# A four-layer graph network on one core: rolling two unrolled gather loops on GpSimd, with the indices copied to a fixed buffer

## The chip, the cores and the metric

The kernel runs on one core of a Trainium2 chip. The core has five engines that run side by side: TensorE (PE in the profile), VectorE (DVE), ScalarE (ACT), GpSimd (POOL) and SyncE (SP), and sixteen DMA engines that move data between device memory and on-chip memory. Each engine takes its own list of instructions in order and waits for others on semaphores. The metric is the device time of one execution in microseconds; the lower, the better.

## The reference

Four graph layers work on 100,000 nodes with 64 features each and 50,000 edges, sorted by destination. Each layer normalises its input, applies a ReLU, runs on the graph and is added to the input:

```
edge_index = jnp.stack([src, dst])
h = jnp.maximum(_layernorm(x), 0.0); x = x + _L0_gnn_ref(h, edge_index, W3, b3, W4, b4)   # two convolutions
h = jnp.maximum(_layernorm(x), 0.0); x = x + _L1_gnn_ref(h, edge_index, edge_attr, W, b, eps)
h = jnp.maximum(_layernorm(x), 0.0); x = x + _L2_gnn_ref(h, attn_w, temp, src, dst)       # 8 attention steps
h = jnp.maximum(_layernorm(x), 0.0); x = x + _L3_gnn_ref(h, src, dst)                     # 10 propagation steps
```

The two layers with steps are what this case is about:

```
for k in range(8):                                   # L2
    e = leaky_relu((h @ w_src)[src] + (h @ w_dst)[dst])
    a = _edge_softmax(e, dst, n)
    h = segment_sum(h[src] * a[:, None], dst);  th = th + h * temp[k + 1]
for step in range(10):                               # L3
    h = segment_sum((h * src_norm[:, None])[src], dst) * dst_norm[:, None]
    out = out + w[step + 1] * h
```

Each step needs, for every edge, the row of its source node, and the next step needs the rows that this one made.

## The kernel before

**Seats.** Every edge has a seat: 128 partitions by 392 columns (`COLS`). The columns are worked on in chunks of 14 (`CH`), so there are 28 chunks (`NCH`), taken in 14 pairs; chunk 2i uses buffer half 0 and chunk 2i+1 half 1. A chunk of gathered rows lies in `G[:, s]`. One gather fetches one column: 128 rows of a table, one to a partition, by 128 indices in an on-chip column. So a chunk costs 14 instructions `DMA_INDIRECT` on POOL. All gathers go through the helper `gather` (line 575) and all scatters through `scatter` (line 579), so their line tells little and their tiles tell which is which.

**Ordering the seats.** An edge whose source is no destination of any edge has nothing left after a step. A phase near the start works out for each edge after how many steps it is dead, in `LEVELS + 1` = 5 rounds (lines 680 to 705). In each round DVE makes flags and a squeezed list of the positions that still live, and then waits (line 1851) for `look_done`; POOL stores the flags to `flagtab` and gathers for each listed position the flag there. `look_at` gathers a chunk by `listI` into `got`, and `look_landed` waits until an earlier chunk in that half has landed. `short_cols`, a number known only at run time, says how many columns the list has. The pairs 1 to 13 are written out 13 times, each under its own `If`. While POOL gathers, DVE, PE and ACT work on pairs of dense tiles (`dense_pairs`, line 1850). In the profile all these arrays are the tile `X`, in whose space they lie early on.

**The steps.** The first sweep of a layer covers all columns (`sweep`, line 830), in a real loop. It copies each chunk's indices to the small fixed buffer `idxs` (line 842), waits for that copy on `pool_step`, and gathers by `idxs`. Later steps need only the columns still alive, and these are `narrow_sweep` (lines 866 to 884). It reads the width of the step (`wide_to`), and then has 14 bodies written out, one for a pair, each under its own `If`; these gather by `idxC` directly, since in written-out code the column is known. There are 7 calls in the attention layer (lines 941 to 945, the tile names `alt_d` and `even_d`) and 10 in the last layer (lines 975 to 979, `tab`, `alt_e` and `even_e`).

**What orders a step.** DVE computes on each chunk when its gathers have landed and releases its buffer (`used`). ACT stores the new rows to the other table (`raw_stored`). After the last pair `front_sums` gathers `tcar` and `FR`; DVE carries sums across partitions; POOL scatters the front row (`f_stored`); DVE makes new indices (`step_done`); and the next narrow sweep starts. In the last layer POOL also scatters 14 finished columns to `out` in each step (`early_rows`): 10 right behind the sweep, 4 behind `front_sums`. On DVE, the narrow steps are real loops of 14 turns with an `If` already (lines 2503 and 2728). There the skipped turns come first and the executed ones last; on POOL it is the other way round.

Of the kernel before, what the change touches and what calls it, by code (L numbers as in the profile page):

```python
# [3 lines left out]
def _build(nc, x, src, dst, edge_attr, W3, b3, W4, b4, W1, b1, eps, attn_w, temp, out):  # L4
# [15 lines left out]
    CH = 14  # L20
    NCH = 28
# [26 lines left out]
    with ctx:  # L48
# [21 lines left out]
        flagtab = dram("flagtab", [EP, 1])  # L70
# [11 lines left out]
        idxC = sb("idxC", [P, COLS], i32)  # L82
# [58 lines left out]
        G = sb("G", [P, 2, CH, AW])  # L141
        idxs = sb("idxs", [P, 2, CH], i32)
        look = sb("look", [P, 2, CH])
# [52 lines left out]
        def early(k, n=1):  # L196
            return flat[:, k * COLS:(k + n) * COLS]
# [5 lines left out]
        live1, qs, live, depth, flags, got, pos = (early(k) for k in range(19, 26))  # L203
        pays, steps_of = [early(26), early(27)], [early(28).bitcast(i32), early(29).bitcast(i32)]
        bit = early(30).bitcast(i32)
        list1, listI = early(31), early(33).bitcast(i32)
# [35 lines left out]
        pool_step = sem("pool_step")  # L242
# [18 lines left out]
        looked = [sem("looked0"), sem("looked1")]  # L261
# [84 lines left out]
        sp_waited, pool_waited, pe_waited = sem("sp_waited"), sem("pool_waited"), sem("pe_waited")  # L346

        def cols(t, c, n=CH):

            return t[:, ds(c * n, n)]  # L350
# [28 lines left out]
        HALF_CH = CH // 2  # L379
# [175 lines left out]
        def _(pool):  # L555
            r_step = Reached(pool, "pool_steps")
# [13 lines left out]
            def last_row(table):  # L570

                pool.reg_add(bound, zero, table.shape[0] - 1)

            def gather(to, table, index, s):
                pool.indirect_dma_start(to, None, table, bass.IndirectOffsetOnAxis(ap=index, axis=0),  # L575
                                        bounds_check=bound, oob_is_err=False).then_inc(s, 16)
# [91 lines left out]
            r_fls = Reached(pool, "pool_fls")  # L668
            r_cs = Reached(pool, "pool_cs")
            r_cr = Reached(pool, "pool_cr")  # L670

            def look_at(c, s):
                for j in range(c * CH, c * CH + CH):
                    gather(got[:, j:j + 1], flagtab, listI[:, j:j + 1], looked[s])

            def look_landed(s):
                pool.wait_ge(looked[s], r_lk[s].more(16 * CH))
                pool.sem_inc(pool_waited, 1)

            with pool.Fori(0, LEVELS + 1):  # L680
                pool.wait_ge(flags_ready, r_fl.more(1))
                pool.sem_inc(pool_waited, 1)
                pool.dma_start(flagtab.rearrange("(p j) f -> p (j f)", p=P), flags[:, :]).then_inc(flags_stored, 16)
                pool.wait_ge(counts_ready, r_cr.more(1))
                pool.sem_inc(pool_waited, 1)
                pool.dma_start(counts, cn[:, 0:1]).then_inc(counts_stored, 16)
                pool.wait_ge(counts_stored, r_cs.more(16))
                pool.sem_inc(pool_waited, 1)
                pool.dma_start(row[:, 1, 0:P], counts.rearrange("p o -> o p")).then_inc(counts_loaded, 16)
                pool.wait_ge(flags_stored, r_fls.more(16))  # L690
                pool.sem_inc(pool_waited, 1)
                pool.wait_ge(short_ready, r_sh.more(1))
                pool.sem_inc(pool_waited, 1)
                last_row(flagtab)
                short_cols = pool.value_load(shortI[0:1, 0:1], min_val=0, max_val=COLS)
                for s in (0, 1):
                    look_at(s, s)
                for i in range(1, NCH // 2):
                    with pool.If(short_cols > i * (2 * CH)):
                        for s in (0, 1):  # L700
                            look_landed(s)
                            look_at(2 * i + s, s)
                for s in (0, 1):
                    look_landed(s)
                pool.sem_inc(look_done, 1)

            r_ag = [Reached(pool, f"pool_ag{h}") for h in (0, 1)]
# [158 lines left out]
            def narrow_sweep(table, k, W, done, rest, widths=WI):  # L866

                wide_to = pool.value_load(widths[0:1, ds(k, 1)], min_val=0, max_val=COLS)
                last_row(table)
                for i in range(NCH // 2):  # L870
                    with pool.If(wide_to > i * (2 * CH)):
                        for s in (0, 1):
                            pool.wait_ge(used[s], r_used[s].reg)
                            pool.sem_inc(pool_waited, 1)
                            r_used[s].skip(1)
                            pool.wait_ge(raw_stored[s], r_raw[s].reg)
                            pool.sem_inc(pool_waited, 1)
                            r_raw[s].skip(16)
                            if i == 0 and s == 0:
                                pool.wait_ge(f_stored, r_fs.reg)  # L880
                                pool.sem_inc(pool_waited, 1)
                            for j in range(CH):
                                at = (2 * i + s) * CH + j
                                gather(G[:, s, j, 0:W], table, idxC[:, at:at + 1], rest if s == 1 and j >= HALF_CH else done[s])

            def front_sums(table, at, last, W):

# [1891 lines left out]
```

## Time and profile before

| | us |
|---|---|
| median of 3 runs (8398.11 to 8404.0) | 8399.45 |
| the profiled execution, its own time | 8399.45 |
| its span from first to last instruction | 8397.8 |
| POOL busy | 5647.6 (67%) |
| DVE busy | 5415.4 (64%) |
| PE / ACT busy | 1683.1 / 822.7 |

POOL busy does not count the short time between two gathers. Waits, register operations and branches are not counted as busy on any engine, and they have no row of their own: they show only as idle time before the next row. "issue" as a releaser means that the profile shows nothing for which the engine waited; "remote" means much the same for a wait that finds no partner. A `q` behind an engine (POOLq) is its instruction queue, the part that takes waits and branches.

### The profile page before, as it was taken

The page shows a single profiled execution, that of the slowest core. Times are in us where ns is not written, and L with a number is a line of the kernel's source. Part 1 is how long each engine was busy: PE and PEld are TensorE (multiplying, and loading weights), DVE is VectorE, ACT ScalarE, POOL GpSimd, SP SyncE. Part 2 cuts the span into 40 slices and gives each one's busy share as a digit, 9 for nine tenths or more (in the row PEclk, how much of TensorE's full clock was granted, in tenths as well). Part 3 has the DMA queues.
Part 4 walks back from the last instruction along what each step waited for, and adds up shares of the span by engine and source line. Part 5 has one row for each costly group of instructions (what it writes and reads, how often), then busy time and mean ns, then how long its engine had stood idle before and what let it go on. Part 6 is the DMA issues. An engine that isn't in the chain of part 4 may idle for free.

```text
span 8397.8 us, 62391 instructions
## 1 busy us (share of the span) xinstructions
PE 1683.1 (20%) x7784; PEld 1226.0 (15%) x7784; DVE 5415.4 (64%) x18625; ACT 822.7 (10%) x2010; POOL 5647.6 (67%) x5560
## 2 busy tenths in 40 slices
PE   5744435310355135500022101000000000000000
PEld 1233324210244024300022101000000000000000
DVE  6778868758988634367788788666556664445520
ACT  0011112100122521100000000000006000000000
POOL 6777767656777767667677573666650767777777
PEclk8755555555555555555555555555555555555555
DMA  7034324310355433933444213243323222433310
GB/s 259 0 88 97 93 63 108 74 34 9 89 130 125 100 93 96 300 84 104 123 110 111 68 46 80 50 45 46 40 33 87 46 60 51 42 43 42 39 22 19
DMA packets 1197995, 661.22 MB, mean 79 GB/s; under 512 B 1057323, under 2 KB 1070560, under 8 KB 1195204
## 3 DMA queue, kind: packets, MB, share of 16 engines
q10 hardware_dynamic: 880608, 373.78, 16.3%
q0 software_dynamic: 174720, 155.54, 12.7%
q1 hardware_dynamic: 142436, 129.95, 5.1%
q14 instruction: 225, 1.84, 0.1%
q8 instruction: 6, 0.10, 0.0%
HBM read 236.69 MB, written 425.58 MB: 79 GB/s over the span
## 4 chain that ended last, share of the span: by engine, by line
POOL 40%; DVE 26%; issue 21%; DMA 7%; ACT 3%; PE 1%; DVEq 1%; POOLq 1%; ACTq 1%; SPq 0%
POOL G L575 18%; POOL X L575 7%; DVE G L2160 5%; POOL pair L575 5%; POOL seatmap L579 5%; POOL out L579 4%; DVE st L1624 2%; ACT wide_block L1166 2%; DVE xm L1641 1%; DMA G<-tab,idxs 1%; DVE wide_block L1645 1%; POOL wide_block L575 1%; DVE xm L1654 1%; DVE G L2472 1%; DMA G<-alt_d,idxC 1%
## 5 line engine op out<-in xcount | busy, mean ns | idle before, releaser
L575 POOL DMA_INDIRECT G<-tab,idxs x1008 | 1053.5, 1045 | 362.6 <-issue 288.0
L575 POOL DMA_INDIRECT X<-flagtab,X x588 | 623.3, 1060 | 232.5 <-issue 230.7
L575 POOL DMA_INDIRECT G<-alt_e,idxC x420 | 439.0, 1045 | 145.5 <-issue 133.5
L1315 PE MATMUL TR<-w4T,shared 128*128 128x64 f32 x2356 | 490.1, 402 | 156.4 <-ACT shared L1030 156.4
L575 POOL DMA_INDIRECT pair<-lookup,idxs x392 | 421.8, 1076 | 141.9 <-issue 117.7
L1315 PEld LDWEIGHTS TR<-w4T,shared 128*128 128x128 f32 x2356 | 476.6, 313 | 249.2 <-issue 249.2
L575 POOL DMA_INDIRECT X<-in_x,dst_gat x392 | 422.5, 1078 | 124.7 <-issue 124.7
L579 POOL DMA_INDIRECT seatmap<-vals,idxs x392 | 406.3, 1036 | 140.8 <-issue 116.6
L575 POOL DMA_INDIRECT G<-alt_d,idxC x392 | 403.4, 1029 | 138.4 <-issue 132.2
L1624 DVE BATCH_NORM_STATS2 st<-xin 128x6 f32<-128x64 f32 x3136 | 419.2, 211 | 111.5 <-issue 62.7
L1332 PE MATMUL HP<-ident,tcar 128*64 128x128 f32 (+1 forms) x21 | 8.7, 415 | 2273.0 <-DVEq L1549 2262.4
L1292 PE MATMUL TR<-ident,wide_block 128*128 128x128 f32 x882 | 219.0, 424 | 754.3 <-DVEq L1691 514.5
L1012 ACT ACTIVATE lnw<-lnw,lneps 128x14 f32<-128x14 f32 (+1 forms) x340 | 104.4, 307 | 2662.5 <-DVEq L1635 2610.3
L2639 DVE TENSOR_TENSOR G<-G,chn 128x320 f32<-128x320 f32 (+2 forms) x165 | 83.0, 536 | 411.2 <-DMA G<-alt_e,idxC 203.9
L1325 PE MATMUL TR<-w1Te,hT 64*128 64x64 f32 x1568 | 182.1, 420 | 779.3 <-ACT hT L1020 779.3
L2160 DVE SCALAR_TENSOR_TENSOR G<-G,chn 128x64 f32<-128x64 f32 x1092 | 312.5, 286 | 39.1
L1332 PEld LDWEIGHTS HP<-ident,tcar 128*64 128x64 f32 (+1 forms) x21 | 3.2, 150 | 2276.3 <-issue 2276.3
L575 POOL DMA_INDIRECT G<-even_e,idxC x252 | 264.4, 1049 | 83.5 <-issue 74.1
L575 POOL DMA_INDIRECT G<-tab,idxC x252 | 261.9, 1039 | 79.7 <-issue 79.7
L579 POOL DMA_INDIRECT out<-X,dst_out x252 | 247.9, 984 | 97.6 <-issue 81.9
L1020 ACT ACTIVATE hT<-TR 128x512 f32<-128x512 f32 (+1 forms) x358 | 184.0, 537 | 1216.7 <-PE TR L1292 1182.7
L1641 DVE SCALAR_TENSOR_TENSOR xm<-lnw,xin 128x320 f32<-128x320 f32 (+1 forms) x672 | 277.1, 467 | 34.0 <-DVE lnw L1633 25.8
(526 smaller groups left out, 7721.8 us busy)
## 6 DMA issues: line engine op xcount, KB each, us to landing
tab<-wide_block ACTq DMA_DIRECT2D x294, 448.0 KB, 3.9
tab<-rowsB ACTq DMA_DIRECT2D x98, 448.0 KB, 3.9
xin<-tab SPq DMA_DIRECT2D x84, 448.0 KB
raw<-G ACTq DMA_DIRECT2D x84, 448.0 KB
xin<-in_x SPq DMA_DIRECT2D x56, 448.0 KB, 5.0
tab<-wide_block ACTq DMA_DIRECT2D x2, 12544.0 KB, 55.5
out<-shared ACTq DMA_DIRECT2D x56, 448.0 KB, 5.9
staged<-wide_block SPq DMA_DIRECT2D x20, 1120.0 KB, 5.6
```

Of the source, the lines that this page charges most:

```text
L575: pool.indirect_dma_start(to, None, table, bass.IndirectOffsetOnAxis(ap=index, axis=0), bounds_check=bound, oob_is_err=False).then_inc(s, 16)
L579: pool.indirect_dma_start(table, bass.IndirectOffsetOnAxis(ap=index, axis=0), frm, None, bounds_check=bound, oob_is_err=False).then_inc(s, 16)
L1012: nc.scalar.activation(lnw[:, 4, 0:R], lnw[:, 3, 0:R], ACT.Sqrt, bias=lneps[:, 0:1], scale=1.0 / D).then_inc(sd_ready, 1)
L1020: last = nc.scalar.activation(hT[:, a:b, :].rearrange("p a b -> p (a b)"), T[:, a * P:b * P], ACT.Copy)
L1166: last = nc.scalar.activation(rows[s][:, j, :], part[:, j, :], ACT.Relu, bias=scales[:, s, 1, j:j + 1], scale=scales[:, s, 0, j:j + 1])
L1292: last = nc.tensor.transpose(T[:, q * P:(q + 1) * P], rows[:, 2 * q:2 * q + 2, :].rearrange("p a b -> p (a b)"), ident[:, :])
L1315: last = nc.tensor.matmul(T[:, r * D:(r + 1) * D], U[:, r % 2, r // 2, :], w4T[:, :], start=True, stop=True)
L1325: last = nc.tensor.matmul(T[:, at:at + D], hT[h * D:(h + 1) * D, r // 2, :], w[h * D:(h + 1) * D, :], start=True, stop=True)
L1624: last = v.bn_stats(st[:, r, :], xr[:, r, :])
L1641: v.scalar_tensor_tensor(xm[:, a0:a1, :], wide(m_sum[:, a0:a1]), -0.5, xr[:, a0:a1, :], ALU.mult, ALU.add)
L1645: v.scalar_tensor_tensor(to, xm[:, 0:R, :], 0.0, wide(rs), ALU.max, ALU.mult).then_inc(dve_step, 1)
L2160: v.scalar_tensor_tensor(G[:, s, j, 0:W], before, go[:, j:j + 1], G[:, s, j, 0:W], ALU.mult, ALU.add).then_inc(dve_step, 1)
```

## The change

Both written-out runs of bodies become real loops. A gather in a loop can't name a column that depends on the turn, so the indices of each chunk are first copied to `idxs`, as the wide sweeps do. In the rounds that look up flags, the result also lands in a fixed buffer `look` and is copied from there to `got` (`take`), and a register counts the executed turns, since the last two chunks must be taken behind the loop. In `narrow_sweep`, `f_stored` is now waited for in each executed turn, behind the copy.

```diff
             def look_at(c, s):
-                for j in range(c * CH, c * CH + CH):
-                    gather(got[:, j:j + 1], flagtab, listI[:, j:j + 1], looked[s])
-
-            def look_landed(s):
+                pool.tensor_copy(idxs[:, s, :], cols(listI, c)).then_inc(pool_step, 1)
+                pool.wait_ge(pool_step, r_step.more(1))
+                pool.sem_inc(pool_waited, 1)
+                last_row(flagtab)
+                for j in range(CH):
+                    gather(look[:, s, j:j + 1], flagtab, idxs[:, s, j:j + 1], looked[s])
+
+            def take(c, s):
                 pool.wait_ge(looked[s], r_lk[s].more(16 * CH))
+                pool.sem_inc(pool_waited, 1)
+                pool.tensor_copy(cols(got, c), look[:, s, :]).then_inc(pool_step, 1)
+                pool.wait_ge(pool_step, r_step.more(1))
                 pool.sem_inc(pool_waited, 1)
...
-                for i in range(1, NCH // 2):
-                    with pool.If(short_cols > i * (2 * CH)):
+                pool.reg_mov(at_turn, 0)
+                with pool.Fori(1, NCH // 2) as i:
+                    with pool.If(i * (2 * CH) < short_cols):
                         for s in (0, 1):
-                            look_landed(s)
+                            take(2 * i + (s - 2), s)
                             look_at(2 * i + s, s)
+                        pool.reg_add(at_turn, at_turn, 1)
+                last_turn = pool.snap(at_turn, min_val=0, max_val=NCH // 2 - 1)
                 for s in (0, 1):
-                    look_landed(s)
+                    take(last_turn * 2 + s, s)
                 pool.sem_inc(look_done, 1)
...
             def narrow_sweep(table, k, W, done, rest, widths=WI):
 
                 wide_to = pool.value_load(widths[0:1, ds(k, 1)], min_val=0, max_val=COLS)
-                last_row(table)
-                for i in range(NCH // 2):
-                    with pool.If(wide_to > i * (2 * CH)):
+                with pool.Fori(0, NCH // 2) as i:
+                    with pool.If(i * (2 * CH) < wide_to):
                         for s in (0, 1):
...
-                            if i == 0 and s == 0:
+                            pool.tensor_copy(idxs[:, s, :], cols(idxC, 2 * i + s)).then_inc(pool_step, 1)
+                            pool.wait_ge(pool_step, r_step.more(1))
+                            pool.sem_inc(pool_waited, 1)
+                            if s == 0:
                                 pool.wait_ge(f_stored, r_fs.reg)
                                 pool.sem_inc(pool_waited, 1)
+                            last_row(table)
                             for j in range(CH):
-                                at = (2 * i + s) * CH + j
-                                gather(G[:, s, j, 0:W], table, idxC[:, at:at + 1], rest if s == 1 and j >= HALF_CH else done[s])
+                                gather(G[:, s, j, 0:W], table, idxs[:, s, j:j + 1], rest if s == 1 and j >= HALF_CH else done[s])
```

POOL's list shrinks from 1262 rows to 752 (a row is one instruction, or a run of like ones with their count); the other engines' lists keep theirs.

On POOL, in the rounds that look up flags, one of the 13 bodies read before (L699 is the `If`, L337 the register that a wait needs):

```order
L699 COMPARE_AND_BRANCH
L337 REGISTER_ALU
L575 DMA X<-flagtab,X 128x1 x14
L337 REGISTER_ALU
L575 DMA X<-flagtab,X 128x1 x14
L699 UNCONDITIONAL_BRANCH
```

and the one body of the loop reads now, for its first half and its end (L708 is the `If`, L707 the loop, L684 the copy from `look` to `got`, L674 that of the indices):

```order
L708 COMPARE_AND_BRANCH
L337 REGISTER_ALU
L684 ISA
L684 COPY X<-look 128x14
L337 REGISTER_ALU
L674 ISA
L674 COPY idxs<-X 128x14
L337 REGISTER_ALU
L572 REGISTER_ALU
L575 DMA look<-flagtab,idxs 128x1 x14
```

Two copies, each with a wait for it, stand ahead of each 14 gathers where only the wait for the landing stood.

On POOL, in the narrow sweeps of the attention layer, one of the 14 bodies before (L871 is the `If`, L342 the counts of `used` and `raw_stored`):

```order
L871 COMPARE_AND_BRANCH
L342 REGISTER_ALU x2
L575 DMA G<-alt_d,idxC 128x67 x14
L342 REGISTER_ALU x2
L575 DMA G<-alt_d,idxC 128x67 x14
L871 UNCONDITIONAL_BRANCH
```

and the second half of the loop's body now, with its end (L889 is the copy, L881 the `If`, L880 the loop):

```order
L342 REGISTER_ALU
L342 ISA
L889 COPY idxs<-idxC 128x14
L337 REGISTER_ALU
L572 REGISTER_ALU
L575 DMA G<-alt_d,idxs 128x67 x14
L881 UNCONDITIONAL_BRANCH
L880 REGISTER_ALU
L880 COMPARE_AND_BRANCH
```

One copy stands ahead of each 14 gathers, and each turn, executed or skipped, ends with a counter and a second branch.

## Rows read from the trace of the kernel before

**Rows 1.** The page, chain that ended last, by engine

```profile
POOL 40%; DVE 26%; issue 21%; DMA 7%; ACT 3%; PE 1%; DVEq 1%; POOLq 1%; ACTq 1%; SPq 0%
```

**Rows 2.** Groups by line on POOL: count, then busy, mean ns, idle before

```profile
L575 POOL DMA_INDIRECT X<-flagtab,X x588 | 623.3, 1060 | 232.5 <-issue 230.7 <-DMA X<-flagtab,X 1.8
L575 POOL DMA_INDIRECT G<-alt_e,idxC x420 | 439.0, 1045 | 145.5 <-issue 133.5 <-DMA even_e<-G 6.2 <-DMA alt_e<-FR,fidx 3.9
L575 POOL DMA_INDIRECT G<-alt_d,idxC x392 | 403.4, 1029 | 138.4 <-issue 132.2 <-DMA even_d<-G 6.2
L575 POOL DMA_INDIRECT G<-even_e,idxC x252 | 264.4, 1049 | 83.5 <-issue 74.1 <-DMA even_e<-FR,fidx 7.9 <-DVEq L2654 1.2
L575 POOL DMA_INDIRECT G<-tab,idxC x252 | 261.9, 1039 | 79.7 <-issue 79.7
L575 POOL DMA_INDIRECT G<-even_d,idxC x224 | 230.6, 1029 | 74.2 <-issue 73.3 <-DMA alt_d<-G 0.9
L842 POOL COPY idxs<-idxA 128x14 int32 x72 | 20.1, 279 | 13.5 <-issue 10.6 <-DMA tab<-fown,fidx 1.8 <-DMA alt_d<-G 1.0
L642 POOL COPY idxs<-X 128x14 int32 (+1 forms) x28 | 11.1, 398 | 13.2 <-POOL X L652 7.0 <-DMA lookup<-X 6.2
L652 POOL COPY X<-pair 128x28 f32 (+1 forms) x28 | 8.5, 303 | 1.4 <-DMA pair<-lookup,idxs 1.3
```

**Rows 3.** The timeline (start, length) on POOL, end of a narrow sweep

```profile
7770.21 1.01 POOL L575 DMA_INDIRECT G<-alt_e,idxC  x1 [0.30 <-issue]
7771.52 1.04 POOL L579 DMA_INDIRECT out<-wide_block,oidx  x1 [0.30 <-issue]
```

**Rows 4.** The timeline on POOL, between two chunks of a wide sweep

```profile
3609.62 1.01 POOL L575 DMA_INDIRECT G<-tab,idxs  x1 [0.30 <-issue]
3610.63 0.21 POOL L842 COPY idxs<-idxA 128x14 int32 x1
3611.72 1.03 POOL L575 DMA_INDIRECT G<-tab,idxs  x1 [0.88 <-POOL idxs L842]
```

**Rows 5.** The timeline on POOL, between two chunks of the source lookup

```profile
826.56 1.01 POOL L575 DMA_INDIRECT pair<-lookup,idxs  x1 [0.31 <-issue]
827.57 0.21 POOL L652 COPY X<-pair 128x28 f32 x1
828.05 0.20 POOL L642 COPY idxs<-X 128x14 int32 x1 [0.27 <-POOL X L652]
829.11 1.03 POOL L575 DMA_INDIRECT pair<-lookup,idxs  x1 [0.87 <-POOL idxs L642]
```

**Rows 6.** Waits on POOL, whole run: us in total, times, longest

```profile
POOL G L575 <- POOL idxs L842: 61.8, 70, 1.0
```

**Rows 7.** Waits on DVE while the seats are ordered, 1210 to 2197

```profile
DVE X L1819 <- POOLq L705: 125.1, 5, 40.3
```

**Rows 8.** The timeline on DVE, first chunk of last-layer steps 2 and 6

```profile
6920.17 0.23 DVE L2628 COPY chn<-cont 128x14 f32 x1 [5.88 <-remote]
...
7757.96 0.22 DVE L2628 COPY chn<-cont 128x14 f32 x1 [11.84 <-remote]
```

**Rows 9.** The timeline on POOL, the last scatter of the program

```profile
8392.99 0.98 POOL L579 DMA_INDIRECT out<-X,fidx  x1 [0.30 <-issue]
```

**Rows 10.** The timeline, end of the fourth flag round, POOL and DVE

```profile
1878.99 1.01 POOL L575 DMA_INDIRECT X<-flagtab,X  x1 [0.30 <-issue]
1882.26 0.36 DVE L1819 COPY X<-X 128x392 f32<-128x392 f32 x1 [40.33 <-POOLq L705]
```

**Rows 11.** The timeline on POOL, first gather of three narrow sweeps

```profile
6136.55 1.19 POOL L575 DMA_INDIRECT G<-alt_d,idxC  x1 [4.99 <-issue]
...
6199.25 1.08 POOL L575 DMA_INDIRECT G<-even_d,idxC  x1 [2.27 <-issue]
...
7922.44 1.33 POOL L575 DMA_INDIRECT G<-even_e,idxC  x1 [1.96 <-DMA even_e<-FR,fidx]
```

**Rows 12.** The timeline on POOL, a gather in a wide sweep

```profile
3750.31 1.01 POOL L575 DMA_INDIRECT G<-tab,idxs  x1 [2.17 <-issue]
```

More of the change, by code:

```diff
@@ L670, in _ @@
             r_cr = Reached(pool, "pool_cr")
+            at_turn = pool.alloc_register("pool_turn")
             def look_at(c, s):
-                for j in range(c * CH, c * CH + CH):
-                    gather(got[:, j:j + 1], flagtab, listI[:, j:j + 1], looked[s])
-            def look_landed(s):
+                pool.tensor_copy(idxs[:, s, :], cols(listI, c)).then_inc(pool_step, 1)
[5 more added lines that the diff above has]
+            def take(c, s):
                 pool.wait_ge(looked[s], r_lk[s].more(16 * CH))
+                pool.sem_inc(pool_waited, 1)
+                pool.tensor_copy(cols(got, c), look[:, s, :]).then_inc(pool_step, 1)
+                pool.wait_ge(pool_step, r_step.more(1))
                 pool.sem_inc(pool_waited, 1)
```

## The prediction

> **What bounds the kernel now.** I read the chain first: 40% of it is POOL work and 21% "issue" [rows 1]. No engine is full, so the question is who waits for whom where the change acts. The groups on POOL come next [rows 2]. The gathers it touches are `X<-flagtab` (588) and the five groups that read `idxC` (252, 392, 224, 420 and 252: 1540). Divided by 14 that is 42 chunks in the flag rounds and 110 in the narrow sweeps. In the narrow sweeps nearly all idle time before a gather is "issue", and little is a wait on another engine: POOL itself sets the pace, a gather each 1.31 us (1.01 busy, 0.30 idle) [rows 3]. The waits of DVE say the same of the flag rounds: it stood 125.1 us, in five waits, until POOL's queue let it go [rows 7], although it had dense tiles to do meanwhile. So each microsecond added to POOL in either place should add one to the kernel.
>
> **Counts.** Counting gathers of one sweep in the timeline gives the pairs that each step executes: 9, 5, 3, 2, 1, 1, 1 in the seven narrow attention sweeps (22 pairs, 44 chunks) and 9, 9, 5, 3, 2, 1, 1, 1, 1, 1 in the ten of the last layer (33 pairs, 66 chunks). The flag rounds have 7, 4, 2, 1, 7 pairs. Of 110 chunks 17 are the first of a sweep, so 93 follow another chunk. In the flag rounds 32 chunks lie in the loop, 10 ahead of it.
>
> **1. One copy ahead of each chunk, narrow sweeps.** Before, a chunk follows another with no more than the 0.30 us between any two gathers. The wide sweeps already do what the new code does. There the copy starts as the last gather ends, takes 0.21, and the next gather starts 0.88 later: 2.09 from gather to gather instead of 1.31 [rows 4]. Over the run the copy's mean is 279 ns [rows 2] and the idle time behind it 61.8 us in 70 cases, 0.88 each [rows 6]. So 0.28 + 0.88 - 0.30 = 0.86 us a chunk, and 93 x 0.86 = 80 us. The bounds are the quiet boundary, 0.78 (72 us), and the longer copies of the source lookup, 398 ns [rows 2], which give 0.98 (91 us). Below 72 us I see no way: the wait for the copy empties POOL's queue each time. I take 80.
>
> **2. The first chunk of a sweep.** It costs its copy only where nothing else is late. In the last layer six of the ten sweeps wait for the front row to land, 1.96 us after the scatter ended [rows 11], and the copy now stands ahead of that wait: hidden, 0. If its cover were gone it would cost 1.1 each. The other four, and the seven attention sweeps (2.27, released by issue [rows 11]), are not held by that landing; what they wait for is the indices that DVE makes (`step_done`), behind which the copy stands. They pay about 1.1: 11 x 1.1 = 12 us. Ends: 0 and 17 x 1.1 = 19.
>
> **3. Turns that do nothing.** A skipped body was one forward branch; a skipped turn is a product, a compare, a counter and a jump back. POOL's trace never shows one. DVE's does, since its loops over the same 14 turns skip first: 5.88 us idle ahead of the first chunk in step 2 (5 skipped) and 11.84 in step 6 (13 skipped) [rows 8]. That is (11.84 - 5.88) / 8 = 0.745 us a turn. On POOL the skipped turns come behind the last gather. In the attention sweeps POOL then waits for a store anyway (`tcar`, over 12 us), so they cost nothing. In the last layer 10 scatters follow at once: before, 13 skipped bodies vanish in the ordinary 0.30 of idle [rows 3]. POOL's queue runs ahead of its gathers, and how far is not shown directly. The end of the program bounds it: after the last scatter starts at 8392.99 [rows 9], ten loop turns with a value load and a skipped `If` each fit before the end at 8397.8. At 0.745 they need 7.45 us in 4.8, so the lead is at least 2.6 us; with 1 us for a load it would be near 12. I take 6.5, which with the 1.31 covers 7.8 us. Steps 6 to 10 (13 skipped, 9.7 us) then show 1.9 each, step 5 (12) 1.1, step 4 (11) 0.4, the others nothing: 11 us. Ends: 0 with a long lead; with the short one (3.9 covered) 38; with none 56.
>
> The Trainium skill, Advanced Engine Details and Errata, section Control Flow Timing, puts a compare-and-branch at about 108 ns. By that a skipped turn would be some 0.3 us as an estimate, 13 of them about 4 us, this term near 0 and the total near 8550. DVE's rows disagree, at 0.745 a turn, and the measurement decides.
>
> **4. Two copies in the flag rounds.** The source lookup has the new pattern word for word, a copy out and a copy in. A quiet boundary is 829.11 - 826.56 = 2.55, 1.24 over the ordinary one [rows 5]. With mean copies (303 and 398 ns [rows 2]), 0.27 between them, 0.87 behind and 0.30 less, it is 1.54. There, as in the flag rounds, DVE is busy with dense tiles, so the mean is nearest: 32 x 1.54 = 49 us (quiet: 40). The ten chunks ahead of the loop have one copy: 10 x 0.8 = 8. At the end of a round DVE started 2.26 us after the last gather's end [rows 10], mostly the landing; that and the lead cover the skipped turns (7, 10, 12, 13, 7) but for a little, and two copies with their waits come on top. I take 1 a round: 5 us, ends 2 and, with no lead, 27. Together 62.
>
> **5. Shorter code.** Two attention sweeps that begin an outer turn (alt_d) show 4.99 us where another shows 2.27 [rows 11]: a far jump back, presumably to code that had to be fetched again. If the shorter body spared all of it I would gain 2 x 2.7; with the milder cases of the last layer 9. I take a third, -3; ends 0 and -9. The pauses of 2.17 us that the wide sweeps show about each 112 gathers [rows 12] don't appear inside the narrow sweeps. If rolling brought them, 13 x 1.87 = 24 us more; I take 0, since written-out code elsewhere has them too.
>
> **Sum.** 80 + 12 + 11 + 62 - 3 = 162 us. The profiled execution took 8399.45 us, 1.65 more than its span, and equals the median. So 8399 + 162 = 8561 us.
>
> **Rivals.**
> A. *The skipped turns are not covered* (POOL's queue hardly runs ahead). For it: the gap after each copy shows the queue empty then. Against it: 13 bodies pass in 0.30, and the end of the program. It gives 56 instead of 11 and 27 instead of 5: 8561 + 67 = 8628.
> B. *The flag rounds are hidden* behind the dense tiles, so that term 4 falls away: 8561 - 62 = 8499. For it: DVE is busy over 70% there, and in the fifth round DVE waited under 2 us. Against it: 125.1 us of waiting [rows 7].
> C. *Faster.* The fetches are the real cost, and the copies slip into the shadow of the gathers. Place: the starts of 17 sweeps. All that exceeds the 1.96 of the landing there comes to some 12 us, with a late store issue in the flag rounds 15: 8399 - 15 = 8384. It decides only if a chunk's copy adds under 0.1 us, against the 0.86 of rows 4 and 6. The Trainium skill, Runtime: NRT & Kernel Launch, section Instruction fetch mechanics, says a taken branch to a page outside the current window forces a fetch and a stall. The 4.99 fits that, and by the rule the loops gain at such places; yet it happens in few.
> D. *No change*, because POOL has slack: that needs idle time by releasers other than issue, and rows 2 show next to none.
>
> **How the numbers follow.** Forecast 0.64 (own range 8530 to 8600), A 0.14, B 0.15, a mixture with pauses or slower copies above 8640 0.03, C 0.02, D 0.02. The range runs from B to a little above A: 8500 to 8640. Within 0.2% (17 us) is what a measurement can't tell from no change: slower 0.96, same 0.02, faster 0.02.
>
> **What would show it.** Right: copies of `idxC`, 110 of them, with about 0.88 idle behind each; 42 copies to `idxs` and 42 from `look`; nearly the same number and mean of gathers; the flag rounds longer by some 60 us; after the 28 gathers of a late step an idle time of 1 to 3 us ahead of the scatter to `out`, where 0.30 stood. That idle near 0.30 says the lead is long, near 8 says there is none (A). Shorter waits of DVE at line 1851 than by my terms mean B. Wrong altogether: waits of POOL for stores that shrink by as much as the copies add.

## The result, and the profile after

The changed kernel took 8540.23 us, the median of 4 runs (8532.88 to 8546.38), against 8400.2 us for the kernel before (4 runs, 8398.11 to 8404.0). The ratio is 1.0163, with a 95% interval of 1.0148 to 1.0177: 140 us slower. The forecast was 8561 us, in a range of 8500 to 8640. The profiled execution of the changed kernel was a longer one: its span is 8552.4 us, and a sum over its trace comes to 155 us more than before, not 140. Part 1 below says how much of the difference a run explains.

The page of the changed kernel, the chain by engine and the queue that brings instructions (packets, MB, share):

```profile
POOL 37%; DVE 28%; issue 21%; DMA 7%; ACT 3%; POOLq 1%; PE 1%; DVEq 1%; ACTq 1%; SPq 0%
...
q14 instruction: 123, 1.00, 0.0%
```

The chain is much like that of rows 1: POOL has 37% where it had 40%, DVE 28% where it had 26%, and "issue" the same 21%. Instructions arrived in 123 packets, where the kernel before shows `q14 instruction: 225, 1.84, 0.1%`. So fewer instructions were brought in; the time went the other way.

The groups on POOL (count, then busy, mean ns, idle before and its releasers), which answer to rows 2:

```profile
L575 POOL DMA_INDIRECT look<-flagtab,idxs x588 | 628.6, 1069 | 206.6 <-issue 170.2 <-POOL idxs L674 36.4
L575 POOL DMA_INDIRECT G<-alt_e,idxs x420 | 441.3, 1051 | 151.0 <-issue 120.3 <-POOL idxs L889 21.9 <-DMA alt_e<-FR,fidx 6.1
L575 POOL DMA_INDIRECT G<-alt_d,idxs x392 | 403.7, 1030 | 138.9 <-issue 115.2 <-POOL idxs L889 21.0 <-DMA even_d<-G 2.7
L889 POOL COPY idxs<-idxC 128x14 int32 x110 | 28.9, 262 | 28.9 <-issue 16.5 <-DMA even_d<-G 6.0 <-DMA even_e<-G 6.0
L674 POOL COPY idxs<-X 128x14 int32 (+1 forms) x42 | 13.4, 320 | 55.9 <-DVEq L1847 47.4 <-POOL X L684 8.5
L684 POOL COPY X<-look 128x14 f32 x42 | 11.4, 271 | 9.1 <-DMA look<-flagtab,idxs 9.0
```

The gathers kept their number and their mean (1045 ns became 1051, 1029 became 1030). New are 110 + 42 + 42 copies, with idle time behind them that now has POOL's own copy as its releaser. The waits of POOL for stores (even_d, 6.0, and even_e, 6.0) are those of rows 2, moved from the gather to the copy ahead of it; they hardly changed (6.2 and 6.2 before).

The timeline on POOL between two chunks of a narrow sweep (start, length, instruction, idle before), where rows 3 had 1.31 from gather to gather:

```profile
7509.38 1.00 POOL L575 DMA_INDIRECT G<-even_e,idxs  x1 [0.30 <-issue]
7510.38 0.21 POOL L889 COPY idxs<-idxC 128x14 int32 x1
7511.46 1.03 POOL L575 DMA_INDIRECT G<-even_e,idxs  x1 [0.87 <-POOL idxs L889]
```

It reads almost like rows 4: 2.08 from gather to gather. Over all 93 such boundaries, less the waits for a store that three of them hold, the excess over 1.31 adds up to 79 us.

The same in the flag rounds, where two copies stand between:

```profile
1275.22 1.00 POOL L575 DMA_INDIRECT look<-flagtab,idxs  x1 [0.30 <-issue]
1276.21 0.21 POOL L684 COPY X<-look 128x14 f32 x1
1276.70 0.20 POOL L674 COPY idxs<-X 128x14 int32 x1 [0.27 <-POOL X L684]
1277.74 1.03 POOL L575 DMA_INDIRECT look<-flagtab,idxs  x1 [0.85 <-POOL idxs L674]
```

This quiet one is 2.52 us, and the mean of the 32 is 2.83. The waits of DVE (us, times, longest), which answer to rows 7:

```profile
DVE X L1832 <- POOLq L716: 185.5, 5, 54.0
```

DVE waited 60.4 us longer than the 125.1 before, and that is about what the rounds grew by. Laid side by side at the stores and scatters that divide the program, the two traces differ so: five flag rounds +24.1, +10.9, +4.4, +1.6, +21.5 (62.5 in all, of which 1.9 belong to rows that are gathered right behind the fifth round), narrow attention sweeps +33.3, last-layer steps +56.1, and 2.7 in all the rest.

### The profile page after: what moved, and what is told of

It is laid out like the page before. It is cut to its first block, busy times and chain, and to the rows that moved or that the text cites. A ratio compares the mean times of both kernels' runs of the same rounds, so it can differ in the third digit from the quotient of the medians.

```text
span 8552.4 us, 64167 instructions
## 1 busy us (share of the span) xinstructions
PE 1658.7 (19%) x7784; PEld 1201.8 (14%) x7784; DVE 5422.9 (63%) x18625; ACT 822.9 (10%) x2010; POOL 5712.2 (67%) x5754
## 4 chain that ended last, share of the span: by engine, by line
POOL 37%; DVE 28%; issue 21%; DMA 7%; ACT 3%; POOLq 1%; PE 1%; DVEq 1%; ACTq 1%; SPq 0%
POOL G L575 16%; POOL look L575 7%; DVE G L2173 5%; POOL pair L575 5%; POOL seatmap L579 5%; POOL out L579 4%; DVE st L1637 2%; ACT wide_block L1179 2%; DVE G L2163 1%; DMA G<-tab,idxs 1%; DVE xm L1654 1%; POOL wide_block L575 1%; DVE wide_block L1658 1%; DVE xm L1667 1%; DVE G L2485 1%
## 5 line engine op out<-in xcount | busy, mean ns | idle before, releaser
L575 POOL DMA_INDIRECT G<-tab,idxs x1260 | 1317.7, 1046 | 453.9 <-issue 358.4
L575 POOL DMA_INDIRECT look<-flagtab,idxs x588 | 628.6, 1069 | 206.6 <-issue 170.2
L575 POOL DMA_INDIRECT G<-alt_e,idxs x420 | 441.3, 1051 | 151.0 <-issue 120.3
L575 POOL DMA_INDIRECT G<-alt_d,idxs x392 | 403.7, 1030 | 138.9 <-issue 115.2
L1328 PE MATMUL TR<-w4T,shared 128*128 128x64 f32 x2356 | 465.3, 388 | 157.3 <-ACT shared L1043 157.3
L1328 PEld LDWEIGHTS TR<-w4T,shared 128*128 128x128 f32 x2356 | 451.9, 298 | 249.5 <-issue 249.5
L575 POOL DMA_INDIRECT G<-even_e,idxs x252 | 264.7, 1050 | 92.0 <-issue 73.2
L1338 PEld LDWEIGHTS TR<-w1Te,hT 64*128 64x128 f32 x1568 | 173.3, 327 | 861.6 <-issue 861.6
```

What stands on the lines that cost most here:

```text
L1328: last = nc.tensor.matmul(T[:, r * D:(r + 1) * D], U[:, r % 2, r // 2, :], w4T[:, :], start=True, stop=True)
L1338: last = nc.tensor.matmul(T[:, at:at + D], hT[h * D:(h + 1) * D, r // 2, :], w[h * D:(h + 1) * D, :], start=True, stop=True)
```

## The experiments

**1. Each loop by itself.** The first run rolls the flag rounds and leaves the narrow sweeps written out. The second does the reverse. Shown is a part of each edit against the changed kernel; the copies go with the loops.

```diff
 # flags only: the narrow sweep as before
-                with pool.Fori(0, NCH // 2) as i:
-                    with pool.If(i * (2 * CH) < wide_to):
+                for i in range(NCH // 2):
+                    with pool.If(wide_to > i * (2 * CH)):
...
 # narrow only: the flag rounds as before
-                with pool.Fori(1, NCH // 2) as i:
-                    with pool.If(i * (2 * CH) < short_cols):
+                for i in range(1, NCH // 2):
+                    with pool.If(short_cols > i * (2 * CH)):
```

> Only the flag rounds are rolled into a loop; the narrow sweeps stay written out. My theory (each added copy with its wait costs POOL's time, and POOL sets the pace): the five rounds and what follows them grow by 62 us in the profile, as in the changed kernel, DVE waits about 185 us at its copy behind look_done instead of 125.1, and the time is 8400 + 62 = about 8462 us. Rival (the two halves of the change cost each other something, by a shared code page or by the register pressure): less than 50 or more than 75 us.

> Only the narrow sweeps are rolled; the flag rounds stay as before. My theory: 93 boundaries at 0.86 us, 7 first copies at 1.2, no cost of skipped turns, and about 8 us back from the two attention sweeps and three last-layer sweeps whose start was late: 80 + 8 - 8 = 80 to 90 us, so 8480 to 8490 us, and the flag rounds as before. Rival as for the other half: the two halves don't add up to the 140 us of the whole.

Flags only: 8453.1 us (4 runs), ratio 1.0067 (1.005 to 1.0084), against 8400.8 before, so +52. Narrow only: 8486.19 us (4 runs), ratio 1.0103 (1.0086 to 1.012), +85. Together 137, and the whole change cost 140: the parts add, and neither hides behind the other. The flag rounds at +52 can't be under the dense tiles (rival B). They cost less here than in the profile of the full change (the group on POOL, then the waits of DVE, both with the flag rounds alone):

```profile
L674 POOL COPY idxs<-X 128x14 int32 (+1 forms) x42 | 11.4, 272 | 57.3 <-DVEq L1845 48.7 <-POOL X L684 8.7
```

```profile
DVE X L1830 <- POOLq L716: 178.5, 5, 49.9
```

A mean of 272 ns stands here against 320 there, a mean boundary of 2.71 us against 2.83, and 53.4 us more waiting of DVE against 60.4. The boundaries account for 4 of these 7 us; the gathers of flags took 624.5 us together against 628.6, which is 4 more. What sets either length is not shown.

**2. The copies without the loop.** Is it the loop that costs, or the copy? This run has the copies of the narrow sweeps, but 14 bodies written out; the flag rounds are as before. The cut is against narrow only.

```diff
-                with pool.Fori(0, NCH // 2) as i:
-                    with pool.If(i * (2 * CH) < wide_to):
+                last_row(table)
+                for i in range(NCH // 2):
+                    with pool.If(wide_to > i * (2 * CH)):
```

> The narrow sweeps stay written out, 14 bodies each under its own If, but each chunk gathers by idxs after a copy with its wait, as in the changed kernel; the flag rounds are as before. Theory 1 (the copies with their waits are the whole cost and the loops are free, or give back the late starts): boundaries of 2.09 to 2.3 us as with the loops, the starts of the attention sweeps that open an outer turn stay late (over 6 us from the front scatter to the first gather), so 8 to 10 us slower than the kernel with only the narrow sweeps rolled, about 8495 us. Theory 2 (turns and branches of the loop cost POOL time): it is faster than that kernel, under 8475 us.

It took 8510.56 us (4 runs), ratio 1.0129 (1.0112 to 1.0145): 24 us slower than the loop with the same copies, where I had expected 8 to 10. The copies cost the same in both: away from waits for stores, a boundary between chunks takes 2.17 us in the mean in either kernel. So the cost of a boundary is the copy with its wait, and the loop saves time on balance. The trace of this run on POOL shows where, at an outer turn's start and at the end of a late step:

```profile
5913.95 1.03 POOL L579 DMA_INDIRECT alt_d<-FR,fidx  x1 [7.39 <-DVEq L2569]
5919.10 0.19 POOL L879 COPY idxs<-idxC 128x14 int32<-128x14 int32 x1 [4.12 <-issue]
5920.33 1.05 POOL L575 DMA_INDIRECT G<-alt_d,idxs  x1 [1.04 <-issue]
...
7999.57 1.00 POOL L575 DMA_INDIRECT G<-alt_e,idxs  x1 [0.30 <-issue]
8007.65 1.03 POOL L579 DMA_INDIRECT out<-wide_block,oidx  x1 [7.08 <-issue]
```

The start comes 6.38 us after the scatter, where the loop has 4.57. Behind the last gather, 13 skipped bodies that are written out show up to 7.08 us of idle time, where the loop's 13 skipped turns show 0.30. In the last layer the late starts are 5.9 us against 3.0. Against narrow only, the ends of the last-layer steps are 20.6 us longer in all and the starts of the sweeps 9.0. One part goes the other way: in the attention layer, four of the five starts that are not late take 3.7 us written out (front scatter to first gather; the first sweep's takes 4.57), and every start in the loop takes about 4.54. So entering the loop costs about 0.8.

This kernel fetched 245 packets of instructions, the loop with the same copies 149, and the queue that brings them shows when. Its line between 5886 and 5893 in the kernel before (the late start in which 6.11 us lie between the front scatter and the first gather), and then between 7986 and 8007.7 in this run (the end shown above):

```profile
q14 instruction: 2, 0.02, 0.9%
```

```profile
q14 instruction: 5, 0.04, 1.0%
```

In the kernel before, each of the five late starts has two such packets between the scatter and the gather, and the twelve others have none. In the changed kernel the queue has no line at all between 5757.6 and 6420, which is the attention sweeps from the second one on. At the end of a late step the written-out bodies bring four packets in the kernel before, and all four come ahead of the last gather (7756.4 to 7764.3, last gather at 7770.21). Here they are five, and two of them come behind it. The Trainium skill, Runtime: NRT & Kernel Launch, section Instruction fetch mechanics, says that a branch to code outside the window waits for a fetch; the packets in the late starts agree.

**3. How much a skipped turn costs, and how far POOL's queue runs ahead.** The skipped turns, for which I had 11 us, cost nothing in the result, so their price was measured. Behind each narrow loop stands a second one whose turns are never executed, with 14, 70, 98 or 198 turns.

```diff
+                with pool.Fori(0, 98) as i:
+                    with pool.If(i * (2 * CH) + COLS < wide_to):
+                        for s in (0, 1):
+                            ...
```

> The narrow sweeps rolled, flag rounds as before, and behind each narrow loop a second loop of 14 turns with the same body whose condition is never true: 14 more skipped turns in each of 17 sweeps, nothing else. In a late last-layer step 27 turns are then skipped behind the last gather. Theory 1 (a skipped turn costs POOL's queue 0.745 us as on DVE, hidden so far because the queue runs at least 8.4 us ahead of the gathers): 27 turns are 20.1 us; with a lead of 8.4 to 10.5 us the scatter to out starts 8 to 11 us late in steps 6 to 10, and the attention sweeps show 4 to 7 us; in all 80 to 150 us more than with only the narrow sweeps rolled. Theory 2 (a skipped turn is much cheaper on POOL, about 0.3 us): 27 turns are 8 us, all hidden, no change.

> As the kernel with 14 extra never-true turns behind each narrow loop, but with 98 of them, so that 111 turns are skipped behind the last gather of a late step. With 27 skipped the scatter to out still came 1.31 us behind the last gather. Theory 1 (POOL's skipped turn costs as much as DVE's, 0.745 us, and the queue runs ahead by more than 19 us): 111 turns are 82.7 us, so 60 us or more show in each late step. Theory 2 (a skipped turn of this short loop costs POOL's queue about 0.3 us, and it runs 7 to 10 us ahead): 33 us, less 8 to 11 covered, so 22 to 26 us in each of steps 6 to 10, and 10 to 20 in each attention sweep, where 13 us are covered by the wait for the store. Theory 3 (skipped turns cost almost nothing): under 5 us a step. The outcome gives the price of a turn, with the 27 as a second point.

> The rolled narrow sweeps, each with 70 more turns that are never executed behind the loop, so that a one-pair step of the last layer passes over 83 turns behind its last gather (111 with 98 more turns: 15.65 us idle ahead of the scatter to out, 15.35 above the ordinary 0.30). Two ways to read the run with 98. By its own steps, 103 to 111 turns, a turn costs (15.65 - 12.42) / 8 = 0.40 us; then POOL's queue covers 111 x 0.40 - 15.4 = 29 us, and 83 turns show 15.65 - 28 x 0.40 = 4.3 us of idle time. Or the queue can't be ahead by more than the 14 gathers behind the last copy, 18.3 us; then a turn is (15.4 + 18.3) / 111 = 0.30 us, and 83 turns show 15.65 - 28 x 0.30 = 7.2 us.

> The same with 198 more turns, 211 passed over in a one-pair step. Price 0.40: 15.65 + 100 x 0.40 = 55.7 us idle ahead of the scatter to out. Price 0.30: 45.7 us. DVE's price of a skipped turn, 0.745, would give 90 us.

The times: 14 more 8483.01 us (2 runs; ratio 1.0098, 1.0078 to 1.0118), the same as narrow only; 70 more 8559.8, 98 more 8617.45, 198 more 8957.12 (one run each; the kernel before took 8413.16 beside the runs with 70 and 198, and 8399.68 beside that with 98). Last gather and first scatter to `out` of a one-pair step, with 27, 83, 111 and 211 turns passed over between them (the third also has, first, the step with nine pairs, 103 turns):

```profile
7919.62 1.00 POOL L575 DMA_INDIRECT G<-even_e,idxs  x1 [0.30 <-issue]
7920.92 1.26 POOL L579 DMA_INDIRECT out<-wide_block,oidx  x1 [0.30 <-issue]
```

```profile
7954.17 1.00 POOL L575 DMA_INDIRECT G<-even_e,idxs  x1 [0.30 <-issue]
7964.74 1.39 POOL L579 DMA_INDIRECT out<-wide_block,oidx  x1 [9.58 <-issue]
```

```profile
7322.48 1.17 POOL L575 DMA_INDIRECT G<-alt_e,idxs  x1 [0.30 <-issue]
7336.07 1.03 POOL L579 DMA_INDIRECT out<-wide_block,oidx  x1 [12.42 <-issue]
...
7987.86 1.00 POOL L575 DMA_INDIRECT G<-even_e,idxs  x1 [0.30 <-issue]
8004.54 1.03 POOL L579 DMA_INDIRECT out<-wide_block,oidx  x1 [15.68 <-issue]
```

```profile
8340.96 1.00 POOL L575 DMA_INDIRECT G<-alt_e,idxs  x1 [0.31 <-issue]
8379.37 1.03 POOL L579 DMA_INDIRECT out<-wide_block,oidx  x1 [37.41 <-issue]
```

The added turns lie on one line in these steps: (15.68 - 9.58) / 28 = 0.218 us a turn, and (37.41 - 15.68) / 100 = 0.217. Each of the two readings I had of the run with 98 turns was wrong in its price, 0.40 and 0.30; both took a difference between unlike steps or an assumed lead, and the idle times that I forecast from them (4.3 or 7.2 with 70 more, 55.7 or 45.7 with 198) missed the 9.58 and 37.41. Steps 6 and 10, also with one pair, show about 2 us more in each of the three runs (11.49, 17.60 and 39.34 in step 6); the price of a turn comes out the same there, and what the 2 us are is not shown (were they the end of the queue's lead, it would be 6.9 us there). Followed back, the line gives 83 x 0.218 = 18.1 us for 83 turns, of which 9.58 - 0.30 = 9.3 show. The queue covers 8.8 us, or 40 such turns, and 27 are hidden, as measured. The Trainium skill, Advanced Engine Details and Errata, section Control Flow Timing, gives about 108 ns for a compare-and-branch, and a skipped turn has two of them: 216 ns as an estimate, and the trace agrees with 218 for the added turns. The Trainium skill, Advanced Engine Details and Errata, section Engine Queue Depths, gives GpSimd a queue of 8. The 8.8 us are the time of 6.7 gathers at 1.31 and the 11.2 of the next paragraph that of 8.5, on either side of it.

One thing stays open. Between steps of one run, which differ in how many turns of the *first* loop are skipped, the step is larger: 12.42 us with 5 of them and 15.65 with 13, which is 0.40 a turn, in the run with 98, and 0.38 to 0.44 in the others. These steps do not lie on a line: in the run with 98 the idle time grows by 1.73 from 5 to 9 turns and by 0.39 from 9 to 11. By 0.40 a turn the 13 cost 5.2 us and the lead is 15.4 less than 98 x 0.218 + 5.2, which is 11.2. So 13 turns cost 2.8 to 5.2 us, and the lead is 8.8 to 11.2. Either way they are covered.

**4. The copy issued early.** If the cost is the wait at a copy with nothing behind it in the queue, and neither the copy nor the loop, then a rolled sweep whose copies are issued behind the tenth gather of the chunk before should cost little more than the copies themselves. The flag rounds are as before. For this order the first chunk of a sweep moved ahead of the loop and the last one behind it, and the loop now starts at turn 1.

```diff
-                            pool.tensor_copy(idxs[:, s, :], cols(idxC, 2 * i + s)).then_inc(pool_step, 1)
-                            pool.wait_ge(pool_step, r_step.more(1))
...
+            AHEAD = 10
...
+                    pool.wait_ge(pool_step, r_step.more(1))
...
+                    rows(0, AHEAD)
...
+                        copy_index(c, 1 - s)
+                    rows(AHEAD, CH)
...
+                chunk(0, 1, True)
+                with pool.Fori(1, NCH // 2) as i:
+                    with pool.If(i * (2 * CH) < wide_to):
+                        chunk(1, 2 * i)
+                        chunk(0, 2 * i + 1)
+                chunk(1, None)
```

> Only the narrow sweeps are rolled, and each index copy is issued 10 gathers early: in the middle of the chunk before, behind a wait that the half's last gathers have landed; the chunk then waits for a copy that is long done. It assumes that each step has at least one pair, as here. My theory (not the copy but the emptied queue costs: 0.88 of idle behind a copy against 0.30 behind a gather): a chunk costs its copy alone, 0.2 to 0.3 us instead of 0.86, with no idle of 0.88 behind any but the first. 110 x 0.27 = 30, starts of the attention sweeps 8, less 9 at the late starts: 8425 to 8432 us. Rival (the copy itself, its wait and the register work cost, wherever they stand): 8470 us or more, as with the plain rolled narrow sweeps at 8486.

It took 8400.24 us (10 runs), ratio 1.0002 (0.9992 to 1.0012): no different from the kernel before, and 86 us less than narrow only. It has the same 110 copies and a loop over the same chunks but the first and the last of each sweep. The timeline on POOL around one copy, and then the wait behind these copies in the whole run (us, times, longest):

```profile
7106.63 1.00 POOL L575 DMA_INDIRECT G<-alt_e,idxs  x1 [0.30 <-issue]
7107.62 0.21 POOL L877 COPY idxs<-idxC 128x14 int32 x1
7108.00 1.02 POOL L575 DMA_INDIRECT G<-alt_e,idxs  x1 [0.16 <-POOL idxs L877]
```

```profile
POOL G L575 <- POOL idxs L877: 17.1, 87, 1.0
```

From gather to gather it is now 1.37 us instead of 1.31: a copy between two gathers that nobody waits for at once costs 0.06 here, and 0.09 in the mean of the 93 inside the sweeps (1.43 us against 1.34 between the other gathers). Waited for at once it cost 0.78 at a quiet boundary and 0.86 in the mean. So nine tenths of the price is the wait and not the copy. I had expected 25 to 32 us to remain for copies and starts. All 17 sweeps together took 6.6 us longer than in the kernel before, and their starts 6.1 less (an outer turn's late start went from 6.11 to 3.76 in the attention layer and from 4.01 to 2.96 in the last layer), so the starts paid for the copies. This is rival C's mechanism at the price that it asked for, under 0.1 us a chunk; it ends level and not faster.

**5. The early copy where the kernel before copies and waits.** The same was done to the kernel before: seat scatters, source lookup and the first three wide sweeps. Then this and the rolled narrow sweeps of part 4 in one kernel. The cut is the source lookup of the first; `between()` takes the chunk before and copies the next indices.

```diff
-                for j in range(CH):
+                for j in range(10):
                     gather(pair[:, s, j, :], lookup, idxs[:, s, j:j + 1], found_some[s])
+                between()
+                for j in range(10, CH):
+                    gather(pair[:, s, j, :], lookup, idxs[:, s, j:j + 1], found_some[s])
```

> The kernel before, with the narrow sweeps and flag rounds written out, but the copies that it always had are issued 10 DMAs early: in the seat scatter and source lookup at the start and in the wide sweeps of the first three passes (54 chunks). If the emptied queue is the cost: 54 x 0.58 = 31 us in the wide sweeps, and in the first phase 26 boundaries of scatter (0.7) and 26 of lookup (1.0), 44 us, of which DVE can give at most the 47.3 us that it waits for the lookup. So 8400 - 75 = 8325 us. Rival: the gathers there are bound by something else (landing, DVE), and the time stays within 20 us of before.

> Both: early copies in the first phase and the wide sweeps, and rolled narrow sweeps with early copies; flag rounds written out. If the two are independent, the sum: 8325 + 28 = 8353 us.

The first took 8345.84 us (4 runs), ratio 0.9938 (0.9921 to 0.9955), and the second 8342.96 (4 runs), ratio 0.9937 (0.992 to 0.9953). Both beat the two kernels; the second has the smaller code as well, and its time can't be told from the first. I had expected 8325 and 8353. Of the gain of 54 us in the first, 47 came ahead of the flag rounds, of which 42 were left where the first wide sweep begins. There the kernel before shows this wait of DVE, which the early copies took away whole:

```profile
DVE X L1770 <- POOLq L664: 47.3, 1, 47.3
```

The wide sweeps gave 10 (5.9, 4.0 and -0.1), where I had counted on 31. Waits on POOL from the front scatter ahead of the first of them to the next front scatter, the kernel before and then with early copies:

```profile
POOL tab L579 <- DVEq L2130: 25.1, 1, 25.1
...
POOL G L575 <- POOL idxs L842: 14.1, 16, 1.0
```

```profile
POOL tab L579 <- DVEq L2190: 29.5, 1, 29.5
...
POOL G L575 <- POOL idxs L856: 3.7, 18, 1.0
```

The wait behind the copies fell by 10.4, of which 5.9 arrived. The wait of `tab` for DVE stands ahead of the sweep: its 4.4 us more are most of the 5 that were lost between the flag rounds and the sweep. Behind the sweep POOL waited 1.0 longer for a store and 2.1 longer for DVE. In the third, a stretch of 629 us in both, DVE is busy for 517 and POOL for 441 in the kernel before, and DVE waits for gathered rows only twice (32.6 us): DVE sets its pace, and nothing was gained.

## Why the prediction came out as it did

*The bound.* "Each microsecond added to POOL in either place should add one to the kernel" held: the traces grew by the boundaries, DVE's wait by as much as the rounds, and the two halves add up (52 + 85 against 140).

*1, the copy ahead of a chunk.* 80 us predicted, 79 found. The row of the same pattern elsewhere in the kernel gave it. That the wait at once is the cost, and not the copy or the loop, is shown by the written-out copies, which cost the same, and by the early copy, which leaves 0.09 of the 0.86. That the wait costs by emptying the queue is the reading that fits; no row shows the queue.

*2, the first chunk of a sweep.* 12 us predicted, 1.1 for each start. With the same copies and no loop, four of the five starts that had not been late grew by only 0.4 (to 3.7), so the larger part of what the step predicted came with the loop, which it did not count; for these the size is right by luck. In the attention layer they show about +1.2, as here, where 3.3 to 3.4 was:

```profile
6119.93 1.03 POOL L579 DMA_INDIRECT even_d<-FR,fidx  x1 [7.36 <-DVEq L2579]
6122.57 0.90 POOL L889 COPY idxs<-idxC 128x14 int32 x1 [1.61 <-issue]
6124.49 1.05 POOL L575 DMA_INDIRECT G<-even_d,idxs  x1 [1.03 <-issue]
```

In the last layer the copy stands ahead of the wait for the front row and is hidden, but for 0.3 us at most, in nine of ten sweeps and not in six:

```profile
7943.98 0.99 POOL L579 DMA_INDIRECT even_e<-FR,fidx  x1 [0.30 <-DVEq L2407]
7945.31 0.19 POOL L889 COPY idxs<-idxC 128x14 int32 x1 [0.34 <-issue]
7947.01 1.25 POOL L575 DMA_INDIRECT G<-even_e,idxs  x1 [1.50 <-DMA even_e<-FR,fidx]
```

*5, shorter code.* This term was mis-sized: I took a third of 9. The two starts of rows 11's first kind had been 6.11 and 6.02 us behind the scatter and are 4.58, like all others, although a copy was added; three in the last layer went from 4.0 to 3.0. Against what they would have been with the copy, that is 2 x 2.7 + 3 x 1.0 = 8.4 us. That they were late for instructions to arrive, as the step presumed, is what the two packets in each of them show. Terms 2 and 5 together were 9 in the sum; all starts together came to 2.1.

*3, skipped turns.* This is the step that failed, 11 us predicted and 0 found. The step's test was the idle time behind the last gather of a late step:

```profile
7921.32 1.01 POOL L575 DMA_INDIRECT G<-alt_e,idxs  x1 [0.30 <-issue]
7922.64 1.26 POOL L579 DMA_INDIRECT out<-wide_block,oidx  x1 [0.30 <-issue]
```

The cover of 7.8 us that I took from the end of the program was fair (8.8 to 11.2 measured), though the 1 us for a load in its upper end is shown by no row. The price was not: 0.745 us a turn was carried over from DVE to POOL. On DVE it is right (the starts behind 5, 9, 11, 12 and 13 skipped turns show 5.88, 8.85, 10.37, 11.11 and 11.84 us, one line); on POOL a turn costs 0.22 to 0.40. The estimate of some 0.3 us from the Trainium skill, Advanced Engine Details and Errata, section Control Flow Timing, which I set aside for DVE's rows, lies within what POOL shows. The ends of the term were added up too low as well: 38 and 56 leave out the steps with 9 and with 5 skipped turns, with which they are about 41 and 64. Rival A falls with the price. B fell by the waits of DVE, D by the result.

*4, the flag rounds.* 62 us predicted, 60.6 to 62.5 in the profile and 52 by the timed run of this part alone. 32 boundaries gave 48.5 (49 predicted) in the one and 45 in the other. The ten chunks ahead of the loop gave 6, not 8, since the first copy of a round costs only 0.35, and an end gave 0.46, not 1. The gathers took 5.3 us longer together in the first profile and not in the second. So the step took the longer copies of the lookup for granted, and with the flag rounds alone they were shorter.

The end of the fourth round, POOL and DVE, answers to rows 10:

```profile
1916.80 1.01 POOL L575 DMA_INDIRECT look<-flagtab,idxs  x1 [0.30 <-issue]
1917.81 0.20 POOL L684 COPY X<-look 128x14 f32 x1
1920.18 0.20 POOL L684 COPY X<-look 128x14 f32 x1 [2.17 <-DMA look<-flagtab,idxs]
1920.53 0.36 DVE L1832 COPY X<-X 128x392 f32<-128x392 f32 x1 [41.88 <-POOLq L716]
```

The last take of the first half lies inside the landing of the second.

*The pauses.* I took 0 for them, of a possible 24, and tied them to the rolling. They did appear inside the narrow sweeps, five times, and as often with the narrow loops alone. But they also appear five times, at the same places of the program, where the copies stand in written-out code (part 2; second line), and not once in the loop with early copies (part 4). So they came with the copies that are waited for, not with the loop:

```profile
5523.10 1.01 POOL L575 DMA_INDIRECT G<-alt_d,idxs  x1 [2.00 <-issue]
...
5463.49 1.01 POOL L575 DMA_INDIRECT G<-alt_d,idxs  x1 [2.01 <-issue]
```

That is 5 x 1.7 = 8.5 us that the sum lacked. With it the narrow sweeps close: 79 + 2.1 + 8.5 = 90 against 33.3 + 56.1 = 89.4. Two small terms cancel in that: other gathers together 3 us longer, and 4 us less waiting for the stores behind the attention sweeps.

*The sum.* So 162 was near 155 in the profile because terms of both signs cancelled: +11 for turns that cost nothing and some 7 too much for starts, against 8.5 for pauses left out. That the total came so near is luck in these terms; the 80 was right for its reason, and the 62 in its place and mechanism. In the timed runs the change cost 140. The profiles of the two halves, 52 and 86 us longer than before, show the flag rounds some 7 us and the narrow sweeps 9 us shorter than the profile of the whole does, so both parts were longer in that one execution; why is not shown.

## What to carry over

- When rolling a loop on the engine that issues the gathers, price the copy by its wait: here a copy that is waited for at once costs 0.86 us, and one issued a few instructions before it is needed 0.06 to 0.09. Issued ahead, rolling was free in this kernel; where the old kernel already copies and waits, the same move gained 54 us.
- An engine's queue that runs ahead swallows a bounded stretch of control flow, here 8.8 to 11.2 us. Price that flow on the engine itself: a skipped turn on DVE cost 0.745 us, more than three times that of an added turn on POOL.
- Take the gain from the wait of the engine that is kept waiting (47.3 us of DVE, 47 gained there and 42 kept), not from the idle time that is removed (31 counted, 10 gained).

## What the hardware did that I had not expected

- A skipped turn costs 0.218 us on POOL in a loop none of whose turns runs, the same over a stretch of 28 and of 100 added turns, and 0.745 us on DVE. Behind executed turns of the same loop on POOL it comes out at 0.38 to 0.44, and why is open.
- 13 forward branches over bodies that are written out, each of them longer by two copies, took up to 7.08 us more than the queue covered, while the same 13 as turns of a loop vanished. In the kernel before, with shorter bodies, they vanished too [rows 3]: there the instructions came in four packets, all ahead of the last gather, and with the copies in five, two of them behind it. The loops brought none at such places.
- Gathers that were 1.31 us apart show a pause of 2.0 us now and then (five in 1540) once each chunk waits for a copy of its own, written out or in a loop. Without the copies, and with copies issued early, there are none in the narrow sweeps. No packet of instructions arrives near them. What sets them is open.
